# Banks of heads and of the second block, four rests moved to POOL, and the first sequence's bulk loads on ScalarE's queue

## The diff under test

The banks of the last four heads alternate between 4 and 5 instead of all being 4. In block 1, `fc1` of group 0, tile 0 takes the same bank as the job before it, so that every later job changes sides. Four rests (48, 52, 56, 60) of each sequence but the first go from DVE to POOL. In the first sequence: the loads of both film weights, of `proj` and `ada2` and of a bias go from SP's queue to ACT's; half of the magnitudes of `ada1` and of `qkv` go from ACT to DVE; those of `ada2` are made in two parts, of `fc1` and `fc2` in four, in other slots; and film's condition for e = 3 is placed by the table in slot (0, 0).

```diff
-RAMP_PE = (((0, 2), ('film', 3)), ...
-RAMP_ACT = (((0, 0), ("abs", "proj", 0)), ((0, 4), ("abs", "ada2", 0)), ... ((1, 2), ("abs", "fc1", 0)), ((1, 3), ("abs", "fc1", 1)), ((1, 6), ("load", "fc2")), ((2, 2), ("abs", "fc2", 0)), ((2, 4), ("abs", "fc2", 1)), ((2, 14), ("load", "plain")))
+RAMP_PE = (((0, 0), ('emb', 3, 0)), ((0, 0), ('emb', 3, 1)), ((0, 2), ('film', 3)), ...
+RAMP_ACT = (((0, 0), ("abs", "proj", 0)), ((0, 4), ('abs', 'ada2', 0)), ((0, 5), ('abs', 'ada2', 1)), ... ((1, 1), ("store", "ada2")), ((0, 21), ('abs', 'fc1', 0)), ((0, 23), ('abs', 'fc1', 1)), ((1, 1), ('abs', 'fc1', 2)), ((1, 3), ('abs', 'fc1', 3)), ((1, 6), ("load", "fc2")), ((2, 2), ('abs', 'fc2', 0)), ((2, 4), ('abs', 'fc2', 1)), ((2, 6), ('abs', 'fc2', 2)), ((2, 8), ('abs', 'fc2', 3)), ((2, 14), ("load", "plain")))
...
-LOW_DVE = [e for e in range(KC * HEADS) if e >= FIRST_DVE or e in EXTRA_DVE]
+EXTRA_POOL = (48, 52, 56, 60)
+LOW_DVE = [e for e in range(KC * HEADS) if (e >= FIRST_DVE or e in EXTRA_DVE) and e not in EXTRA_POOL]
...
-    jobs.extend((("o", h), 4) for h in range(H))
+    jobs.extend((("o", h), 4 if h < H - G else 4 + h % 2) for h in range(H))
...
-    return [(name, 6 + n % 2) for n, name in enumerate(names)]
+    twice = names.index(("fc1", 0, 0))
+    return [(name, 6 + (n - (n >= twice)) % 2) for n, name in enumerate(names)]
...
-        parts_of = {w: 2 if CHUNKS[w] > 2 else 1 for w in WEIGHTS}
+        parts_of = {"ada1": 2, "qkv": 2, "proj": 1, "ada2": 2, "fc1": 4, "fc2": 4}
...
-            load_film(sp, 3)
             sp.wait_ge(sq0.sem, sq0(0, TT))
             load_rows(sp, 3)
-            load_ternary(sp, "proj")
-            sp.wait_ge(prep["turned"], 4 * CHUNKS["ada1"])
-            load_film(sp, 2)
-            load_ternary(sp, "ada2")
-            sp.dma_start(bias_fc1, a["L0_cond_b_fc1"].partition_broadcast(P)).then_inc(out_done.sem, 16)
+        def load_bulk(act):
+            load_film(act, 3)
+            load_ternary(act, "proj")
+        def load_more(act):
+            load_film(act, 2)
+            load_ternary(act, "ada2")
+            act.dma_start(bias_fc1, a["L0_cond_b_fc1"].partition_broadcast(P)).then_inc(out_done.sem, 16)
...
-            if first + part > 0:
+            if w not in EARLY:
                 act.wait_ge(prep["abs"], first + part)
...
+        def magnitudes_dve(dve, w, part):
...
+            dve.tensor_reduce(abs_w[:, first + part:first + part + 1], stage[:, part * n:(part + 1) * n], AX.X, ALU.add,
+                              apply_absolute_value=True).then_inc(prep["abs"], 1)
...
             read_early(act, "ada1")
-            magnitudes(act, "qkv", 0)
             magnitudes(act, "qkv", 1)
+            load_bulk(act)
             read_early(act, "qkv")
+            load_more(act)
...
+            magnitudes_dve(dve, "ada1", 1)
             mean(dve, "ada1")
             ternary(dve, "ada1", 0)
             ternary(dve, "ada1", 1)
+            magnitudes_dve(dve, "qkv", 0)
             embed(dve, 0)
...
-            o = banks[:, 4, 0:TT * 2 * LOW].rearrange("p (t s n) -> p t s n", t=TT, s=2)
+            o = banks[:, plan0["o", h][0], 0:TT * 2 * LOW].rearrange("p (t s n) -> p t s n", t=TT, s=2)
...
                 products1(j, [("s", 1), ("pT", 0)])
-                if j is None:
-                    condition(pe, 3, range(2))
```

More of the change, by code:

```diff
@@ L124 @@
 PROJ_AT, PROJ_READ = (((0, 16), (0, 21), (1, 0), (1, 5)), ((0, 15), (0, 22), (0, 23), (1, 5)))
-RAMP_DVE = (((0, 0), ("embed", 3)), ((0, 3), ("film", 3)), ((0, 3), ("mean", "proj")), ((0, 4), ("tern", "proj", 0)), ((0, 8), ("embed", 2)), ((0, 10), ("film", 2)), ((0, 11), ("mean", "ada2")), ((0, 12), ("tern", "ada2", 0)), ((0, 15), ("tern", "ada2", 1)), ((0, 23), ("embed", 1)))
-RAMP_PE = (((0, 2), ('film', 3)), ((0, 3), ('total', 'proj')), ((0, 5), ('emb', 2, 0)), ((0, 7), ('emb', 2, 1)), ((0, 12), ('turn', 'proj', 0, (0, 1))), ((0, 12), ('turn', 'proj', 0, (2, 3))), ((0, 13), ('film', 2)), ((0, 13), ('total', 'ada2')), ((0, 15), ('turn', 'ada2', 0, (0, 1))), ((0, 17), ('turn', 'ada2', 0, (2, 3))), ((0, 19), ('turn', 'ada2', 1, (0, 1))), ((0, 21), ('turn', 'ada2', 1, (2, 3))), ((0, 23), ('emb', 1, 0)), ((0, 23), ('emb', 1, 1)))
@@ L128 @@
-RAMP_ACT = (((0, 0), ("abs", "proj", 0)), ((0, 4), ("abs", "ada2", 0)), ((0, 8), ("read", "proj", 0, (0, 1))), ((0, 10), ("read", "proj", 0, (2, 3))), ((0, 10), ("load", "fc1")), ((0, 14), ("read", "ada2", 0, (0, 1))), ((0, 16), ("read", "ada2", 0, (2, 3))), ((0, 18), ("read", "ada2", 1, (0, 1))), ((0, 20), ("read", "ada2", 1, (2, 3))), ((1, 1), ("store", "ada2")), ((1, 2), ("abs", "fc1", 0)), ((1, 3), ("abs", "fc1", 1)), ((1, 6), ("load", "fc2")), ((2, 2), ("abs", "fc2", 0)), ((2, 4), ("abs", "fc2", 1)), ((2, 14), ("load", "plain")))
+RAMP_DVE = (((0, 0), ('embed', 3)), ((0, 3), ('film', 3)), ((0, 3), ('mean', 'proj')), ((0, 4), ('tern', 'proj', 0)), ((0, 8), ('embed', 2)), ((0, 10), ('film', 2)), ((0, 11), ('mean', 'ada2')), ((0, 12), ('tern', 'ada2', 0)), ((0, 15), ('tern', 'ada2', 1)), ((0, 23), ('embed', 1)))
@@ new lines @@
+RAMP_PE = (((0, 0), ('emb', 3, 0)), ((0, 0), ('emb', 3, 1)), ((0, 2), ('film', 3)), ((0, 3), ('total', 'proj')), ((0, 5), ('emb', 2, 0)), ((0, 7), ('emb', 2, 1)), ((0, 12), ('turn', 'proj', 0, (0, 1))), ((0, 12), ('turn', 'proj', 0, (2, 3))), ((0, 13), ('film', 2)), ((0, 13), ('total', 'ada2')), ((0, 15), ('turn', 'ada2', 0, (0, 1))), ((0, 17), ('turn', 'ada2', 0, (2, 3))), ((0, 19), ('turn', 'ada2', 1, (0, 1))), ((0, 21), ('turn', 'ada2', 1, (2, 3))), ((0, 23), ('emb', 1, 0)), ((0, 23), ('emb', 1, 1)))
@@ new lines @@
+RAMP_ACT = (((0, 0), ("abs", "proj", 0)), ((0, 4), ('abs', 'ada2', 0)), ((0, 5), ('abs', 'ada2', 1)), ((0, 8), ("read", "proj", 0, (0, 1))), ((0, 10), ("read", "proj", 0, (2, 3))), ((0, 10), ("load", "fc1")), ((0, 14), ("read", "ada2", 0, (0, 1))), ((0, 16), ("read", "ada2", 0, (2, 3))), ((0, 18), ("read", "ada2", 1, (0, 1))), ((0, 20), ("read", "ada2", 1, (2, 3))), ((1, 1), ("store", "ada2")), ((0, 21), ('abs', 'fc1', 0)), ((0, 23), ('abs', 'fc1', 1)), ((1, 1), ('abs', 'fc1', 2)), ((1, 3), ('abs', 'fc1', 3)), ((1, 6), ("load", "fc2")), ((2, 2), ('abs', 'fc2', 0)), ((2, 4), ('abs', 'fc2', 1)), ((2, 6), ('abs', 'fc2', 2)), ((2, 8), ('abs', 'fc2', 3)), ((2, 14), ("load", "plain")))
@@ L283, in two_blocks @@
         film_now = fp32(4, KC)
-        mean_w, dequant, inv_w, abs_w = fp32(6), fp32(6), fp32(6), fp32(12)
+        mean_w, dequant, inv_w, abs_w = fp32(6), fp32(6), fp32(6), fp32(16)
         half_neg, rms_eps = fp32(TT), fp32(TT)
@@ L485, in two_blocks @@
         late_jobs = []
-        for job in [("emb", 3, 0), ("emb", 3, 1)] + [step for at in slots() for step in RAMP_PE.get(at, [])]:
+        for job in [step for at in slots() for step in RAMP_PE.get(at, [])]:
             if job[0] == "turn":
@@ L730, in magnitudes @@
                            accum_out=abs_w[:, first + part:first + part + 1]).then_inc(prep["abs"], 1)
+        def magnitudes_dve(dve, w, part):
+            stage, _, rows, cols, _ = WEIGHTS[w]
+            first, end = abs_cols[w]
+            n = rows * cols // P // (end - first)
+            dve.wait_ge(loaded[w], 16)
+            dve.tensor_reduce(abs_w[:, first + part:first + part + 1], stage[:, part * n:(part + 1) * n], AX.X, ALU.add,
+                              apply_absolute_value=True).then_inc(prep["abs"], 1)
         def read_early(act, w):
```

## The program it belongs to

```python
def weight_quant(w):                      # block 0: w_ada1, w_qkv, w_proj, w_ada2, w_fc1, w_fc2
    s = 1.0 / clip(mean(abs(w)), EPS)
    return clip(round(w * s), -1, 1) / s
def bitlinear(x, w, b): return act_quant(x) @ weight_quant(w).T + b
def adaln(x, c, g, w, b):
    scale, shift = split(bitlinear(c, w, b), 2)
    return rmsnorm(x, g) * (1 + scale) + shift
# block 0: 16 heads of 32
q, k, v = bitlinear(adaln(x, c, g1, w_ada1, b_ada1), w_qkv, b_qkv)
x = x + bitlinear(softmax(q @ k.T * hd ** -0.5) @ v, w_proj, b_proj)
x = x + bitlinear(gelu(bitlinear(adaln(x, c, g2, w_ada2, b_ada2), w_fc1, b_fc1)), w_fc2, b_fc2)
# block 1: one head of 512, fp32 weights, film(x) = x * (1 + scale) + shift of cond @ film_w + film_b
h = film(rmsnorm(x, norm1_w), cond, film1_w, film1_b)
x = x + softmax((h @ q_w + q_b) @ (h @ k_w + k_b).T * D ** -0.5) @ (h @ v_w + v_b) @ proj_w + proj_b
x = x + gelu(film(rmsnorm(x, norm2_w), cond, film2_w, film2_b) @ mlp_w1 + mlp_b1) @ mlp_w2 + mlp_b2
```

## Where the time went without the edit

| | us |
|---|---|
| median of 3 runs | 2246.85 (2246.66 to 2249.62) |
| the profiled execution | 2251.33, span 2249.5 |
| busy PE / DVE / ACT / POOL | 1994.8 / 1531.0 / 1146.7 / 736.8 |
| TensorE's mean granted clock | 0.971 of full speed |
| `prob_low` on POOL (L1239), 304 tiles | 340.4, mean 1141 ns |
| `prob_low` on DVE (L1239), 208 tiles | 146.7, mean 745 ns |
| bytes moved | 200.87 MB, mean 89 GB/s |

### Its profile

One profiled execution on the slowest core, in us unless ns is written; L12 is line 12 of the kernel. 1 busy time (PEld: TensorE's weight loads), 2 busy tenths in 40 slices (PEclk: granted clock), 3 DMA queues, 4 the chain that ended last, 5 costly groups with the idle time before them and its releaser, 6 DMA issues.

```text
span 2249.5 us, 40536 instructions
## 1 busy us (share of the span) xinstructions
PE 1994.8 (89%) x13314; PEld 1008.6 (45%) x13491; DVE 1531.0 (68%) x2693; ACT 1146.7 (51%) x2082; POOL 736.8 (33%) x677
## 2 busy tenths in 40 slices
PE   5778868899988998899989998899988998899889
PEld 3245334544444444544444444444444444544434
DVE  4666667875788757875688767875788757875422
ACT  5376653744456443744456443844456443854230
POOL 2164432631245103631244112631244212631021
PEclk8889989999999999999999999999999999999989
DMA  7533633021321223031421223021321223011212
GB/s 268 177 116 143 215 131 99 26 101 41 129 71 46 78 95 99 26 104 39 131 67 45 79 95 99 26 104 39 130 69 40 85 92 102 26 64 50 94 38 94
DMA packets 85529, 200.87 MB, mean 89 GB/s; under 512 B 7612, under 2 KB 48864, under 8 KB 73144
## 3 DMA queue, kind: packets, MB, share of 16 engines
q1 hardware_dynamic: 80296, 183.27, 24.2%
q10 hardware_dynamic: 5008, 14.71, 1.8%
HBM read 161.97 MB, written 35.72 MB: 88 GB/s over the span
## 4 chain that ended last, share of the span: by engine, by line
PE 40%; issue 30%; POOL 16%; DVE 7%; ACT 5%; DMA 1%; POOLq 0%; ACTq 0%; DVEq 0%; SPq 0%
POOL memory L1239 11%; PE banks L1416 8%; PE banks L1417 8%; PE banks L1418 8%; PE banks L1309 5%; PE banks L1374 5%; DVE memory L994 2%; POOL memory L986 1%; PE banks L1291 1%; PE banks L1360 1%; POOL memory L1162 1%; ACT memory L1027 1%; POOL memory L1456 1%; DVE memory L1001 1%; DVE memory L1009 1%
## 5 line engine op out<-in xcount | busy, mean ns | idle before, releaser
L1417 PE MATMUL banks<-memory 128*128 128x512 bf16 x1512 | 574.8, 380 | 22.2 <-DVE memory L1488 6.6
L1416 PE MATMUL banks<-memory 128*128 128x512 bf16 x1438 | 550.9, 383 | 21.8 <-DVE memory L1664 7.1
L1418 PE MATMUL banks<-memory 128*128 128x512 bf16 x1491 | 566.8, 380 | 1.3
L1239 POOL TENSOR_TENSOR memory<-memory 128x512 bf16<-128x512 f32 x304 | 340.4, 1141 | 313.2 <-ACT memory L1228 311.3
L1228 ACT ACTIVATE memory<-banks 128x512 f32<-128x512 f32 x512 | 290.7, 598 | 136.8 <-PE banks L1221 133.9
L1642 POOL TENSOR_TENSOR memory<-memory 128x512 bf16<-128x512 f32 x128 | 144.6, 1132 | 583.6 <-DVE memory L1637 583.6
L1171 PE MATMUL banks<-memory 96*128 96x512 bf16 x512 | 191.4, 401 | 74.1 <-DVE memory L1183 38.9
L1416 PEld LDWEIGHTS banks<-memory 128*128 128x128 bf16 x1536 | 149.3, 97 | 218.4 <-DVE memory L1664 19.3
L1183 DVE TENSOR_REDUCE memory<-banks 128x1 f32<-128x512 f32 x320 | 207.9, 680 | 43.7 <-PE banks L1171 43.3
L1418 PEld LDWEIGHTS banks<-memory 128*128 128x128 bf16 x1536 | 148.9, 97 | 187.4 <-issue 5.4
L1417 PEld LDWEIGHTS banks<-memory 128*128 128x128 bf16 x1536 | 152.3, 99 | 166.1 <-issue 4.9
(11 more groups left out here) (175 smaller groups left out, 2948.4 us busy)
## 6 DMA issues: line engine op xcount, KB each, us to landing
memory<-weight_parts SPq DMA_DIRECT2D x80, 1024.0 KB, 4.8
memory<-head_parts SPq DMA_DIRECT2D x192, 128.0 KB, 2.8
head_parts<-memory SPq DMA_DIRECT2D x64, 256.0 KB, 2.8
memory<-in_x SPq DMA_DIRECT2D x32, 256.0 KB, 3.5
memory<-ada_rows SPq DMA_DIRECT2D x16, 512.0 KB, 4.5
memory<-in_L_cond_w_fc ACTq DMA_DIRECT2D x2, 4096.0 KB, 14.4
memory<-in_L_cond_mlp_w SPq DMA_DIRECT2D x8, 1024.0 KB, 7.5
weight_parts<-memory SPq DMA_DIRECT2D x8, 1024.0 KB, 4.9
```

The costliest lines, as they stand in the source:

```text
L1239: eng.tensor_tensor(prob_lo[:, e % RING], expo[:, e % RING], prob_hi[:, e % RING], ALU.subtract).then_inc(ok.sem, 1)
L1416: pe.matmul(bank, lh, rh, start=(k == 0), stop=False)
L1417: pe.matmul(bank, lh, rl, start=False, stop=False)
L1418: mm = pe.matmul(bank, ll, rh, start=False, stop=(k == KC - 1))
```

## Forecast, written ahead of the run

The prediction took PE to bound the kernel, waiting for others about 20 us in a period. It summed 2246.85 - 12.6 - 10 to about 2224 us, with a range of 2208 to 2240 us.

## Timing with the edit

Change in run time: -0.44%.

| | before | changed |
|---|---|---|
| median of 11 runs each, side by side, us | 2248.82 (2246.4 to 2252.58) | 2238.78 (2235.33 to 2244.2) |
| ratio, 95% interval | | 0.9956 [0.9948, 0.9964] |
| span of the profiled execution, us | 2249.5 | 2237.3 |
| second sequence begins (`rstd_of0` on POOL), us | 321.49 | 313.13 |

The changed kernel is 9.9 us faster (0.0044 of 2248.82), with an interval of 8.1 to 11.7 us. Forecast were 22.6 us less (12.6 and 10). Lines of the changed kernel are 18 higher than before in what follows (L1239 is now L1257, L1256 is L1274); in the first, preparing part they differ otherwise.

What follows compares the result with a forecast made beforehand.

Steps and rivals of the forecast that it cites:

- 10 us were expected of the first sequence: First sequence: the store's own queue, halved first magnitudes and earlier magnitudes in pieces together save 10 us.
- 12.6 of the seven periods after it: Later sequences: overlapping gains of about 1.8 us per period, in seven periods 12.6 us.
- Three steps: Each period: last value product's wait, sequence-end wait and last-column subtractions; about 1.8 of a possible 3.3 us.
- with two banks in turn this wait is gone: Before the last head's value product: alternating banks remove PE's 1.52 us wait for DVE.
- one of four rests on an idle POOL relieves DVE: Last column: moving one of four subtractions lets ACT set the pace, worth 0.2 us in each of four turns.
- The wait at the sequence's end: PE's 1.01 us wait for an add clearing the next product's bank; shifted banks separate them.
- the store of the heads' parts: First sequence: on a queue of its own it should take 4 to 5 us, which saves 5 us.
- Half of the first magnitudes on DVE: First sequence: moving half of ACT's 3.62 us saves 1.4 us before the first ternary pass.
- The magnitudes in pieces: First sequence: PE waits 12.2 us for magnitudes in three places; begun earlier, in pieces, they return 3 to 4 us.
- The feared stall: First sequence: bulk loads stall ScalarE before the 43 us rounding; with slower POOL subtraction, about 2254 us; slower 0.04.

Runs made afterwards that it cites:

- the bare delay: The kernel before with only the first magnitudes of ada1 made twice, delaying all that follows; 2251.25 us, ratio 1.0015 [1.0006, 1.0024].

## Afterwards

### Why the forecast of the gain was too large

**The main cause of the measured 9.9 us is the first sequence.** With all that the change does in the first sequence, and nothing else, the kernel took 2240.02 us beside 2247.58, 8.3 us less (interval 5.4 to 11.5). With the three changes of every sequence, and nothing else, it took 2247.03 beside 2248.36, 1.8 us less and perhaps nothing. The forecast of faster was right; the size was not: 10 us were expected of the first sequence and 12.6 of the seven periods after it, by 1.8 us in each. (Three steps summed to 3.3 us there, and the forecast took 1.8 of them without a row for the overlap.) In the traces, periods in which the granted clock never fell are no shorter with the three changes: 252.36 and 252.55 us in the changed kernel, 251.96 and 252.07 with the three alone, against 252.26 before and 252.08 to 252.49 in five more periods of three kernels without them (with the banks alone changed 251.72, with the rests alone 252.48).

**The step that failed: "with two banks in turn this wait is gone".** PE waited 1.52 us before the last head's value product, and the trace named the reading of the bank as the releaser. The product also needs the head's last rest (the subtraction that leaves a probability's low part), and DVE makes that rest immediately before it reads the bank: the second condition was met at 958.40 us, the product began at 958.73, only 0.3 us later. DVE was busy for 13.81 of the 13.92 us that led up to it, so there was no slack in which the rest could have come sooner. With the banks alone changed, the wait was 1.40 us, released by the rest, and the kernel 2.5 us faster (0.4 to 4.7) in seven periods and the first sequence. In the whole change the wait is 1.50 us. The forecast did mention that the product needs the rests, and did not look where they end. Behind DVE's rest stood yet another condition: with the banks alone changed ACT ended the last exponential at 956.81 us, a rest takes 0.62 us and PE's product before ended at 956.60, so by this estimate some 0.8 us of the wait would stay even beside a free DVE.

**The step that had the wrong sign: one of four rests on an idle POOL relieves DVE.** The forecast was 0.2 us less in each of four turns, with ACT setting the pace. Moved alone, the rests made the kernel 3.1 us slower (2251.48 us; interval 0.9 to 5.2). DVE needs 2.49 us for four rests alone and 1.96 to 2.46 us for three beside one on POOL, the more the longer they overlap; in the page of the changed kernel, its mean rest went from 745 to 814 ns, and 28 rests fewer saved 6.0 us of its time instead of 20.9. The sum took a rest's price from DVE working alone. The little that was saved became waiting: with the rests alone moved, DVE's busy time in the stretch before the last product fell by 0.93 us (13.81 to 12.88) instead of 2.49, and its idle time, for exponentials, grew by 1.23 (0.11 to 1.34), so that the stretch became 0.30 us longer. POOL makes the first rest of a turn, so DVE can begin only with the second exponential. The two causes were not run apart. Reckoned in the changed kernel as if DVE stood still until POOL ends: POOL's rest ran from 943.21 to 944.43, DVE's three from 943.71 took 2.46 us, and 0.72 us of standing still with three times 0.62 (2.49 / 4) are 2.58; at 941.17 the same sum gives 2.46 for 2.35 measured. The Trainium skill, "SBUF — State Buffer", section "SBUF: two separate sides", says that VectorE instructions with two SBUF inputs and GpSimd instructions that read SBUF share a port pair that one of them holds for a whole instruction. The trace agrees with that rule: in all four turns of this column DVE took only 0.11 or 0.12 us less than the sum.

**The wait at the sequence's end was real and its removal was not worth its length.** It went from 1.01 to 0.52 us, and PE then waited 1.44 instead of 1.02 us for DVE's low part of q, which hangs on the normalization of the next sequence: 2.03 and 1.96 us together. By difference (1.8 less 2.5 plus 3.1) the shift of sides is worth about 2.4 us in the whole kernel, with an uncertainty larger than that; it was not run alone.

**In the first sequence the terms were near, for partly other reasons.** Behind the bulk loads in SyncE's queue the store of the heads' parts kept ACT waiting for 10.52 us; on its own queue it is 3.29 us, 7.2 us less where the forecast had 5. But the bulk loads then run beside the round trip of ada's rows, 32 KB stored and read back for all partitions. With the queue alone changed, the rows' store took 4.97 us instead of 1.80, the read back landed 6.5 us after its issue instead of 3.9, their first use came 4.8 us late, and the whole kernel gained nothing measurable (2247.46 us beside 2248.36). Half of `qkv`'s magnitudes on DVE, which the forecast had not counted, let ACT issue the loads at 22.43 instead of 27.03 us. The store of ada's rows was no faster for it, 4.92 us (27.70 to 32.62), but the loads were over when the read back began: from 33 to 34 us the DMA engines moved 57 GB/s, where with the queue alone changed they still moved 418 GB/s from 36 to 37. The read back landed in 3.8 us, the rows were used at 36.49 instead of 40.17 (35.36 before), and most of the gain of the other store stays. The Trainium skill, "DMA: Bandwidth & Descriptors", section "Queues, rings and completion order", says that each DMA engine goes round the queues in turn, packet by packet. The trace agrees in both directions: what was queued behind the bulk loads no longer waits for all of them, and a small transfer that had the engines for itself (1.80 us) now shares them (4.92 and 4.97 us).

Half of the first magnitudes on DVE was forecast to save 1.4 us before the first ternary pass. The pass began 0.55 us earlier (16.17 to 15.62 us): ACT's half ran 1.91 us from 10.93, but DVE began its half at 11.60 us and took 2.28.

The magnitudes in pieces give what was forecast, 3 to 4 us: at the total of `fc1` the changed kernel's lead grows from 4.8 to 8.1 us. ACT, idle for 6.52 us before that point in the kernel before, makes the first pass at 100.71 instead of 111.77 us. With the magnitudes alone changed the second sequence began 4.9 us earlier and the kernel took 2243.91 us beside 2248.89, 3.4 us less (interval 1.3 to 5.4).

**The feared stall came and cost nothing.** The forecast named, as its strongest way to a loss, that the issue of the bulk loads would stop ScalarE just before a rounding. ACT was held for 6.06 us by the issue of the last bulk load, from 38.29 to 44.35 us. The rounding behind it waits for DVE's scales, of which the last begins at 44.47 us, so the room was 0.12 us or little more.

### What to carry to other kernels

A wait that the profile puts down to one releaser ends only as early as the second condition allows: before a term is counted, find the time at which each other condition of the waiting instruction is met. Price an instruction moved to POOL with DVE working beside it, from a stretch in which both run, and charge DVE for what it loses. When bulk loads move to another queue, look for the small transfer on the path that had the engines to itself, and issue the loads early enough to be through before it; here they were through before the read back, and not before the store.

### What the runs showed beyond that

The periods of one execution differ: in the kernel before, from mark to mark, 252.27 to 254.40 us. The stretches of the kernel before that are alike but for the granted clock show why, here in windows of 10 us (busy times of the engines, granted clock, DMA share, GB/s):

```profile
918.45:928.45 10.00, 8.34 (x102) 5.69 (x100) 9.84 (x18) 8.86 (x19) 8.21 (x8) 1.00 0.01 3
928.45:938.45 10.00, 8.19 (x86) 4.71 (x86) 8.90 (x19) 6.50 (x13) 8.31 (x8) 0.83 0.01 3
938.45:948.45 10.00, 9.32 (x142) 5.85 (x143) 7.26 (x18) 7.51 (x17) 4.47 (x4) 1.00 0.01 2
```

Up to three times in a period, and in some periods not at all, TensorE's clock falls from 2.4 to 1.2 GHz for about 3.4 us (0.17 of 10 us lost at half speed) in a column of attention, in ten of eleven cases just after PE had been waiting for DVE's maxima. In the six periods before, a period without a fall takes 252.26 us, one with three 254.31 and 254.41.

The 3.8 us by which the two spans differ behind the start of the second sequence go with this. Counted in windows of 1 us, the clock stood at 1.2 GHz there for 59.0 us of 1928.0 before and for 35.0 us of 1924.2 in the changed kernel, seven falls fewer. Three falls cost a period an estimated 2.1 us (254.36 less 252.26), so seven could be all of the 3.8 us. Over the 68 executions of the kernel before, 0.001 of the mean clock goes with 0.8 us of time. The changed kernel's executions had a mean of 0.977, those of before 0.973, and the part of the first sequence alone 0.975. At 0.8 us for 0.001 the first of these differences would be an estimated 3.2 us. How much of the 9.9 us really came through that, and whether the change or chance made the falls fewer, is not settled; the bare delay moved the time without moving the clock.
